# Two chained graph-attention blocks: packed edge counts, centred x into block 1, and the last shift added in PSUM

### What is the reference?

```python
def gat_conv(x, src, dst, W, a_src, a_dst, b):      # one of the heads
    h = x @ W
    e = leaky_relu(h @ a_src [src] + h @ a_dst [dst], 0.2)
    p = exp(e - segment_max(e, dst)[dst])
    alpha = p / segment_sum(p, dst)[dst]
    return segment_sum(h[src] * alpha, dst) + b

x = layernorm(x + block0(x))     # gat_conv 8 heads, elu, gat_conv 1 head
h1 = relu(layer_norm(gat_conv4(x)) * g1 + be1) + (x @ Wr1 + br1)
h2 = layer_norm(gat_conv1(h1)) * g2 + be2 + (h1 @ Wr2 + br2)
out = layernorm(x + h2)
```

### Which lines change?

The edges are counted with steps in place of ramps, so one difference gives the counts. Each one-hot column has only 128 places (the node's row in its tile), and its value tells the tile: plus 4096 for the upper, minus 1 for the lower. One product then holds both tiles' counts packed in one number, and VectorE unpacks them and adds the self loops. VectorE splits four chunks at the start, and the loads and lists of the opening are reordered. In all softmaxes the leaky score is formed first (ScalarE 0.2 times the score, VectorE the larger of the two), then the top and one exponential. The first conv2 products of head 0 start on the high part alone. In block 1 the products take x minus its mean, which is transposed and split before the root is known; the root's reciprocal scales the dot products, the features and the residual product (in PSUM, by ScalarE), and the residual's bias is added after that. Epsilon enters the statistics as a third group. GpSimd's additions of x and the shifts move behind more chunks. At the end the shift of the last 256 columns is added in PSUM before the last products, and the two halves of the last tile are scaled on VectorE and ScalarE and stored from two queues.

```diff
-FIRST = 2
+FIRST = 4
...
             sp.dma_start(raw[:, 0, 0:D], w1[:, 0, 0, :]).then_inc(single_loaded[0], 16)
             load_x(0)
+            sp.dma_start(edges[:, 0, :], src.rearrange("(p t) -> p t", p=P)).then_inc(edges_loaded, 16)
+            sp.dma_start(edges[:, 1, :], dst.rearrange("(p t) -> p t", p=P)).then_inc(edges_loaded, 16)
             sp.dma_start(raw[:, 0, D:2 * D], w1[:, 1, 0, :]).then_inc(raw_full[0], 16)
             load_x(1)
...
-                pool.wait_ge(eps_set, 1)
-                if n == 2:
-                    pool.wait_ge(eps_done, 1)
-                pool.tensor_tensor(ve[:, i:i + 1], mv[:, i, 1:2], eps_sums[:, i:i + 1] if n == 2 else eps_col[:, :],
-                                   ALU.add).then_inc(ve_done, 1)
-                pool.wait_ge(ve_done, NT * n + i + 1)
-                pool.tensor_tensor(rstd[:, i:i + 1], ve[:, i:i + 1], half[:, :], ALU.pow).then_inc(rstd_done, 1)
+                to = rstd0 if n == 0 else rstd
...
+            def leaks(a):
+
+                act.wait_ge(scores_bc, a + 1)
+                for i in range(NT):
+                    act.wait_ge(a_dst_done, before(a) + heads_of(a) * (i + 1))
+                    for k in range(heads_of(a)):
+                        at = s_at(a, k)
+                        act.activation(e1[:, first_head(a) + k, i, :], ps[:, at:at + N], ACT.Identity,
+                                       bias=a_d[:, pair(a, k, i)], scale=SLOPE).then_inc(leak_done, 1)
...
-                    for k in range(first_head(a), first_head(a) + heads_of(a)):
-                        c = 2 * k + i
-                        at = masked_at(a, k - first_head(a), i)
-                        act.activation(e1[:, k, i, :], at, ACT.Exp, bias=bias1[:, c:c + 1]).then_inc(e_done, 1)
-                        act.activation(at, at, ACT.Exp, bias=bias2[:, c:c + 1], scale=SLOPE).then_inc(e_done, 1)
+                for n, i in enumerate(order):
+                    act.wait_ge(masked, before(a) + heads_of(a) * (n + 1))
+                    for k in range(heads_of(a)):
+                        at = masked_at(a, k, i)
+                        act.activation(at, at, ACT.Exp, bias=top[:, pair(a, k, i)], scale=-1.0).then_inc(e_done, 1)
...
             projected_tile_hi(A_CONV2, 0)
             chunks_hi(0, 2)
-            act.wait_ge(a_dst_done, before(A_CONV2) + 2)
+            leaks(A_CONV2)
             projected_tile_hi(A_CONV2, 1)
             exps(A_CONV2, (0, 1))
...
+
+                lo, hi = NAT_PIECES[0]
+                act.wait_ge(mean_done, i + 1)
+                act.activation(x_sb[:, i, lo:hi], ps[:, NAT_AT[i] + lo:NAT_AT[i] + hi], ACT.Identity,
+                               bias=minus_mean[:, i:i + 1]).then_inc(wide_centred, 1)
+
...
             layer_norm(3, 0, x_sb[:, 0, :], y[0])
+            cols = OUT_HALVES[1]
+            act.wait_ge(half_centred, 1)
+            act.wait_ge(rstd_done, 3 * NT + 2)
+            act.activation(x_sb[:, 1, cols], centred_half, ACT.Copy, scale=rstd[:, 1:2]).then_inc(act_normed, 1)
+            act.wait_ge(act_normed, len(ON_ACT) + 1)
+            act.dma_start(out[P:N, cols], x_sb[:, 1, cols]).then_inc(stored, 16)
 
...
+            def count_edges():
+
+                for t in range(ET):
                     pe.wait_ge(hot_done, t + 1)
-                    if t < ACT_RAMPS:
-                        pe.wait_ge(ramp_act_done, NT + t + 1)
+                    if t < ACT_STEPS:
+                        pe.wait_ge(step_act_done, t + 1)
                     else:
-                        pe.wait_ge(ramp_dve_done, t - ACT_RAMPS + 1)
-                    for i in range(NT):
-                        last = pe.matmul(ps[:, COUNT_AT[i]:COUNT_AT[i] + N], hot(t, 1)[:, i * P:(i + 1) * P],
-                                         ramp(t), start=t == 0 and i == 0, stop=t == ET - 1, skip_group_check=True)
-                        if t == ET - 1:
-                            last.then_inc(counted, 1)
-
-            def count_loops():
-
-                pe.wait_ge(ident_cast, 1)
-                pe.wait_ge(ramp_act_done, NT)
-                for i in range(NT):
-                    pe.matmul(ps[:, COUNT_AT[i]:COUNT_AT[i] + N], ident_b, ramp(ET + i),
-                              start=False, stop=False, skip_group_check=True)
-
+                        pe.wait_ge(step_dve_done, t - ACT_STEPS + 1)
+                    last = pe.matmul(ps[:, STEPS_AT:STEPS_AT + 1 + N], hot(t), step(t), start=t == 0, stop=t == ET - 1)
+                last.then_inc(counted, 1)
...
+                return product(ACC, i, node_tile(zT_hi, c, i), node_tile(zT_lo, c, i), slot_hi(c), slot_lo(c),
+                               False, False, passes=passes)
+
+            pe.wait_ge(z_hi_done, 1)
+            for c in (0, 1):
+                chunk(2, c)
+                first_accumulate(c, 1, passes=FIRST_TWO)
             pe.wait_ge(z_lo_done, 1)
             clear_acc(0)
-
-            def rest_of_head(h, scores_at=1):
-                for c in range(CH):
+            for c in (0, 1):
+                first_accumulate(c, 1, passes=LAST_ONE)
+                first_accumulate(c, 0).then_inc(chunk_used, 1)
+
...
-            idle = WT_AT[0]
-            keep_warm(10, idle)
 
             def transpose_x1(i):
 
-                pe.wait_ge(x1_done, i + 1)
+                pe.wait_ge(wide_centred, i + 1)
                 for k in range(KD):
-                    at = X1T_AT[i] + k * P
+                    if k == X1T_PARTS[0]:
+                        pe.wait_ge(rest_centred, i + 1)
+                    at = X1T_AT[i][0] + k * P if k < X1T_PARTS[0] else X1T_AT[i][1] + (k - X1T_PARTS[0]) * P
...
             transpose_x1(0)
-            keep_warm(4, idle)
-
-            def wide_product(q, at, i, biased=False, passes=ALL):
+            keep_warm(2, PROJ)
...
+            def residual_bias(part, i):
+
+                pe.wait_ge(pick_set, 3)
+                pe.wait_ge(bias_row_done, 2)
+                pe.wait_ge(r_scaled, R_ORDER.index((part, i)) + 1)
+                to = 4 * BANK + i * HC + part * HW
+                pe.matmul(ps[:, to:to + HW], bias_pick[0:BIAS_ROWS, :], bias_rows[part],
+                          start=False, stop=True, skip_group_check=True).then_inc(r_done, 1)
...
             for i in range(NT):
                 for q in wr1b:
                     if i == 0 and q["k"] == 3:
                         aggregate_half(A_GAT1B)
+                    if i == 0 and q["k"] == 5:
+                        residual_bias(0, 0)
+                        residual_bias(0, 1)
...
+            pe.wait_ge(shift_added, 1)
             pe.wait_ge(r2_added, 1)
             for q in wr2[H1_PART:]:
                 r2_product(q, 1, piece=0).then_inc(chunk_used, 1)
...
                 for t in range(first, end):
-                    dve.tensor_scalar(hot(t, 1), iota_ps, edges_f[:, 1, t:t + 1], None, ALU.is_equal)\
+                    dve.tensor_scalar(hot(t), iota_ps[:, 1:1 + P], row_of[:, t:t + 1], weight_of[:, t:t + 1], ALU.is_equal, ALU.mult)\
                        .then_inc(hot_done, 1)
...
-                if not in_block0(a):
-                    dve.wait_ge(scores_bc, a + 1)
                 if is_gat1(a):
                     dve.wait_ge(h_lo1_done, 2 * late(a) + 2)
+                dve.wait_ge(leak_done, before(a) + NT * n)
+                for i in range(NT):
+                    for k in range(n):
+                        at = s_at(a, k)
+                        dve.tensor_tensor(masked_at(a, k, i), ps[:, at:at + N], e1[:, first_head(a) + k, i, :], ALU.max)\
+                           .then_inc(leaky_done, 1)
...
-                           .then_inc(masked, 1)
-                upto = before(a) + 2 * n
-                dve.wait_ge(masked, upto)
-                dve.wait_ge(a_dst_done, upto)
-                d, of = a_d[:, small(a)], small(a)
-                dve.scalar_tensor_tensor(cap1[:, of], top, -SLOPE, d, ALU.mult, ALU.add).then_inc(cap_done, 1)
...
+            for i in range(NT):
+                projected_lo(0, i)
+            dve.wait_ge(h_lo0_done, NT)
+            leaky_scores(0)
+
+            in_upper = ps[:, T_AT:T_AT + N]
+            in_lower = ps[:, COUNT_AT:COUNT_AT + N]
+            dve.wait_ge(sums_copied, 1)
+            dve.scalar_tensor_tensor(packed, step_sums[:, 0:N], -1.0, ps[:, STEPS_AT + 1:STEPS_AT + 1 + N],
+                                     ALU.mult, ALU.add).then_inc(packed_done, 1)
+            dve.wait_ge(packed_done, 1)
+            dve.tensor_scalar(in_upper, packed, PACK - 1.5, ROUND, ALU.add, ALU.add).then_inc(rounded, 1)
+            dve.wait_ge(rounded, 1)
+            dve.tensor_scalar(in_upper, in_upper, ROUND, 0.0, ALU.subtract, ALU.max).then_inc(unpacked, 1)
+            dve.wait_ge(unpacked, 1)
+            dve.tensor_tensor(in_lower, in_upper, packed, ALU.subtract).then_inc(unpacked, 1)
+            dve.wait_ge(unpacked, 2)
```

(109 more changed lines are left out.)

449 lines of the change are left out of this document (232 added, 217 removed).

### What did one profiled run look like?

The page is one execution under the profiler, slowest core; times in us unless marked ns, Lnnn a source line. Parts: engine busy times, 40 slices in busy tenths (PEclk is TensorE's granted clock), DMA queues, the critical chain, the costliest instruction groups (busy, mean ns, idle before and its releaser), DMA issues.

```text
span 371.1 us, 6198 instructions
## 1 busy us (share of the span) xinstructions
PE 355.4 (96%) x2104; PEld 304.1 (82%) x2104; DVE 219.4 (59%) x570; ACT 213.7 (58%) x373; POOL 247.6 (67%) x170
## 2 busy tenths in 40 slices
PE   7899979999999999999999999998988999999994
PEld 4788868888988988898898898897666788888883
DVE  3996766428328345543741923736776788763875
ACT  4996466756755664673765665565352667244601
POOL 2789619595866947849668595692268976397911
PEclk9999999999999999999999999999999999999999
DMA  7979936637637536754663752755073256436002
GB/s 250 320 244 262 389 128 197 224 95 250 178 96 257 184 134 180 241 172 126 215 239 98 251 174 91 241 188 204 0 219 134 90 165 193 165 94 242 8 0 85
DMA packets 24544, 65.15 MB, mean 176 GB/s; under 512 B 1952, under 2 KB 3024, under 8 KB 24528
## 3 DMA queue, kind: packets, MB, share of 16 engines
q1 hardware_dynamic: 20720, 55.19, 44.7%
q10 hardware_dynamic: 3808, 9.76, 8.8%
HBM read 64.15 MB, written 0.79 MB: 175 GB/s over the span
## 4 chain that ended last, share of the span: by engine, by line
PE 71%; ACT 7%; DVE 6%; issue 6%; POOL 5%; DMA 4%; SPq 0%; POOLq 0%; DVEq 0%; ACTq 0%
PE ps L918 52%; PE ps L1202 7%; PE ps L1003 6%; DMA raw<-in_L_gnn_W 4%; POOL ring_lo L364 3%; ACT ring_hi L351 2%; PE ps L982 1%; PE ps L1268 1%; PE ps L1036 1%; ACT rows_hc L689 1%; POOL ring_lo L380 1%; ACT z L689 1%; PE ps L968 1%; ACT am L689 1%; POOL x_sb L619 1%
## 5 line engine op out<-in xcount | busy, mean ns | idle before, releaser
L364 POOL TENSOR_TENSOR ring_lo<-raw,ring_hi 128x768 fp32r<-128x768 f32 x94 | 170.7, 1851 | 75.1 <-ACT ring_hi L351 75.0
L351 ACT ACTIVATE ring_hi<-raw 128x768 fp32r<-128x768 f32 x96 | 77.5, 851 | 35.2 <-PE ps L918 28.6
L380 POOL TENSOR_TENSOR ring_lo<-raw,ring_hi 128x512 fp32r<-128x512 f32 (+1 forms) x40 | 59.7, 1521 | 24.0 <-ACT ring_hi L373 23.9
L1402 DVE CUSTOM_DVE_ANT_0 e<-ps,att 128x768 f32<-128x768 f32 (+1 forms) x54 | 40.0, 796 | 51.3 <-PE ps L918 48.7
L918 PE MATMUL ps<-ring_hi,zT_hi 128*128 128x512 f32 (+1 forms) x256 | 69.4, 346 | 0.9 <-DVE zT_lo L1558 0.6
L918 PE MATMUL ps<-ring_lo,zT_hi 128*128 128x512 f32 (+1 forms) x256 | 67.4, 338 | 0.0
L918 PE MATMUL ps<-ring_hi,zT_lo 128*128 128x512 f32 (+1 forms) x256 | 67.2, 338 | 0.0
L918 PE MATMUL ps<-ring_hi,xT_hi 128*128 128x512 f32 x192 | 51.3, 343 | 2.3 <-POOL ring_lo L364 1.0
L918 PE MATMUL ps<-ring_lo,xT_hi 128*128 128x512 f32 x192 | 50.3, 339 | 0.0
L918 PE MATMUL ps<-ring_hi,xT_lo 128*128 128x512 f32 x192 | 50.2, 338 | 0.0
L918 PEld LDWEIGHTS ps<-ring_hi,zT_lo 128*128 128x128 f32 x256 | 43.2, 188 | 5.6
(11 more groups left out here) (163 smaller groups left out, 562.2 us busy)
## 6 DMA issues: line engine op xcount, KB each, us to landing
raw<-in_L_gnn_W SPq DMA_DIRECT2D x54, 768.0 KB, 4.4
raw<-in_L_gnn_Wr SPq DMA_DIRECT2D x8, 768.0 KB, 4.3
att<-in_L_gnn_a_src ACTq DMA_DIRECT2D x10, 384.0 KB, 4.6
att<-in_L_gnn_a_dst ACTq DMA_DIRECT2D x10, 384.0 KB, 5.4
raw<-in_L_gnn_W SPq DMA_DIRECT2D x4, 384.0 KB, 6.1
x_sb<-in_x SPq DMA_DIRECT2D x3, 256.0 KB, 5.7
rows_hc<-in_L_gnn_b SPq DMA_DIRECT2D x1, 512.0 KB, 6.3
rows_hc<-in_L_gnn_g SPq DMA_DIRECT2D x1, 512.0 KB, 7.2
```

Of the source, the lines that this page charges most:

```text
L351: eng.activation(slot_hi(c), raw_chunk(c), ACT.Copy).then_inc(hi_done, 1)
L364: eng.tensor_tensor(slot_lo(c), raw_chunk(c), slot_hi(c).bitcast(F32), ALU.subtract)\
L380: eng.tensor_tensor(ring_lo[:, q["ring_at"]:q["ring_at"] + w], raw[:, q["raw_group"], q["raw_at"]:q["raw_at"] + w], ring_hi[:, q["ring_at" ...
L1402: dve.tensor_tensor_reduce(junk[:, at:at + w], of[:, (k - first_head(a)) * w:(k - first_head(a) + 1) * w], att[:, half_at * row + k * w:ha ...
```

### How fast was the old version?

| what | value |
|---|---|
| median of three runs | 373.37 us |
| the profiled execution's own time | 373.22 us |
| its span | 371.1 us |
| TensorE (PE) busy | 355.4 us, 96% |
| VectorE (DVE) busy | 219.4 us, 59% |
| ScalarE (ACT) busy | 213.7 us, 58% |
| GpSimd (POOL) busy | 247.6 us, 67% |
| PE in 40 to 55 us of the span | 12.39 of 15.00 us busy |
| PE in 130 to 247 us | 117.00 of 117.00 us busy |
| PE in 266 to 271 us | 3.51 of 5.00 us busy |
| PE in 271 to 282 us | 9.99 of 11.00 us busy |
| PE in 357 to 371.1 us | 8.73 of 14.10 us busy |
| PE waits for x of tile 1 in block 1 | 1.0 us, once |
| PE waits for low parts of weight chunks from GpSimd | 1.0 us, twice |

### Faster or slower?

Faster: a run takes 2.5% less time than it did.

After the change the kernel takes 364.48 us (median of four runs, 364.27 to 364.58). Runs of the kernel before on the same chip have a median of 374.2 us (373.24 to 375.13). The ratio is 0.9748, with a 95% interval of 0.9717 to 0.978. On one later occasion the same two kernels stood at 365.03 and 372.8 us (ratio 0.9784, 0.9752 to 0.9816). So the change is worth 8 to 10 us. The two traces, whose executions took 373.22 and 364.43 us, have spans of 371.1 and 362.6 us: 8.5 us to account for (the other 0.3 us lie outside the spans).

The account below looks back on a forecast made before the run. The prediction took TensorE, busy for 96% of the span, to set the time. Gains of 3.8 (opening), 3.8 (join), 0.5 (last ELU) and 1.1 us (end) sum to 9.2 us, so 364.2 us, range 361.0 to 368.0.

Parts of the forecast that it names:

- opening: Start of the kernel: fewer counting matmuls, earlier weights of head 0 and a shorter wait behind them gain 3.8 us.
- Counting saves 3.9 us of TensorE: Opening: counting's 66 matmuls, about 7.5 us, become 32, so TensorE saves 3.9 us.
- The chain to the weights of head 0 becomes the limit; 2.5 us earlier: Opening: ScalarE's copied sums, then seven VectorE steps in place of three, limit; weights come 2.5 us earlier.
- Starting on the high part and moving one dot product takes 1.3 us of the 1.75 us wait: Behind head 0's weights: the 1.75 us wait for the first ELU pair's low part shrinks by 1.3 us.
- Most of a 0.8 us wait for the chunks is saved by VectorE's splitting: Opening: chunks now split by VectorE may save most of a 0.8 us wait.
- The last ELU of block 0 gives 0.5 us: End of block 0: its last ELU gains 0.5 us.
- The join gives 3.8 us: Between the blocks: 2.7 us less in front, 0.9 at tile 1, 0.6 before conv2; GpSimd may take 0.5 back: 3.8 us.
- way to slower: Longer softmax chain no longer fits beneath a head's products: 1.5 us in each of seven heads, about 376 us; slower 0.02.
- The end gives 1.1 us: Behind the last matmul: additions of 0.42 and 0.19 us with hand-over vanish, two stores issue side by side: 1.1 us.

### Why was the prediction right, and where it was not?

The measured 364.48 us lies 0.3 us from the forecast 364.2 and inside the range of 361.0 to 368.0, but that is partly chance. The forecast gain was 9.2 us; the traces have 8.5, and the medians gave 9.7 on one occasion and 7.8 on another. Two terms were too small, by 1.6 us (opening) and 0.2 us (last ELU), and 0.4 us in the heads were not forecast; against that, 2.9 us were missing: 2.2 us lost in block 1, 0.6 at the end and 0.2 at the join (rounded). The errors nearly cancel.

**The main cause.** TensorE is busy for 96% of the span before and after. The kernel became faster where TensorE lost work or waits: 5.4 us in the opening, of which the 34 fewer counting matmuls are 2.8 to 3.2 us (put back as matmuls on zeros, the kernel took 368.27 us against 365.03), and 3.6 us at the join of the blocks, of which the root's removal from the path is 1.6 to 1.9 us (with the root put back in front of the transposes it took 366.65 us). A dot product moved ahead in VectorE's list is another 0.8 us of the opening. Of the 9.0 us about 3.5 were not isolated by any run: the split chunks, the shorter softmax of head 0 and the rest of the join are read from the traces alone.

**"Counting saves 3.9 us of TensorE": nearly right.** It went from 7.13 to 3.53 us, so 3.6 us. The forecast scaled a row of 32 matmuls at 3.66 us, which holds the tail of the last one; from their first start to the next product it is 3.41 us.

**"The chain to the weights of head 0 becomes the limit; 2.5 us earlier": right in kind, mis-sized.** TensorE does wait for VectorE there, but only 0.68 us. VectorE finishes the weights at 38.19 us in place of 41.47, 3.3 us earlier, and TensorE takes them 3.64 us earlier, as it was 0.4 us late for them before. The seven VectorE steps of unpacking and masking ran from 32.02 to 35.1 us, and the softmax behind them took 3.1 us with one exponential per tile. This is the largest mis-sized term of the gain: 1.1 us at TensorE.

**"Starting on the high part and moving one dot product takes 1.3 us of the 1.75 us wait": the size holds at the wait, and the first half of the reason failed.** The first product behind the wait moved 5.1 us, 1.5 us more than the weights, and undoing either step brings about 0.75 us of that wait back. But with the start on the high part undone, the scores of head 2 came only 0.1 us later, while the dot product alone put back made them 0.77 us later. TensorE is not what limits that stretch: VectorE and ScalarE make the three ELU pairs in turn, and a start that TensorE gets earlier than them it waits for later. At the scores of head 2 the whole opening is 5.38 us ahead, against the 3.8 forecast: 3.64 us up to the weights of head 0 and 1.74 us behind them. The forecast took the later heads to run without a gap, but the kernel before also waited 0.52 us at the scores of head 1 and 0.62 us at 70.55 us of the span, both for the low part of an ELU pair; the second wait has no counterpart after the change.

**"Most of a 0.8 us wait for the chunks is saved by VectorE's splitting": right, with a new wait that was not seen.** The waits of 0.18 and 0.81 us for split chunks are gone; no run undoes the splitting alone. But the small load of block 0's first bias (24 KB) is now issued at 4.10 us in place of 1.75, as it stands behind ScalarE's first split in the list, and TensorE waits for it: 0.33 us in the first trace, 1.15 us when the same kernel was run again.

**"The last ELU of block 0 gives 0.5 us": right.** From the scores of head 7 to those of conv2 it is 0.73 us.

**"The join gives 3.8 us": right as far as the join goes, with a cost left out behind it.** From conv2's scores to the scores of block 1's first heads the kernel gained 3.64 us: 2.43 us of it from the first aggregation product to the first product of block 1 (forecast 2.7), 1.08 at tile 1 (0.9), and only 0.13 before conv2's weights (0.6). These parts of the forecast, less the 0.5 us that GpSimd's chunks might take back, make 3.7 and not 3.8. GpSimd's chunks took nothing back: TensorE has no wait for them in the trace after.

The step that the prediction put at nothing is the price of the new softmax order in block 1: TensorE waits 1.19 and 0.71 us for the softmax weights there, and the stretch with the two softmaxes is 2.0 us longer once the moved bias is taken out. The prediction named this mechanism only as its way to slower, in the heads of block 0. There it cost 0.6 us at head 1, whose weights come 7.42 us behind its scores in place of 6.82, and nothing in the five heads behind (151.60 us, all busy). It did not look at block 1, where the scores are two heads at a time and ScalarE's list had other work first. From the start of the scores to the last weights, the first two heads take 10.1 us in place of 9.4 and the last two 9.9 in place of 8.3. With the leaky scores moved ahead of the chunk splits, these became 9.6 and 8.3 us, the two waits fell to 0.67 us and zero, and the distance from these scores to those of GAT2 shrank by 0.38 us only, since VectorE's h1 came next. The first wait is also a matter of what TensorE has to do meanwhile: it reaches those weights 9.0 us behind the scores in place of 9.9, of which 0.66 us are the products of the bias that now stand elsewhere. That share is reckoned from the traces; no run puts the bias back. The loss has nothing to do with the join itself: with the root put back, so that the join was 1.9 us longer, the two waits kept their size (1.22 and 0.69 us).

**"The end gives 1.1 us": the step that failed is the pair of stores.** The addition (0.42 us) and GpSimd's addition with its hand-over (0.27 us by the starts of the root) went as forecast. The last 0.4 us, credited to two queues, did not come: the last store is issued 2.5 us behind the last matmul's start in place of 3.35 (at 368.8 us before), but the kernel ends 2.65 us behind that issue, where it was 2.3 us before. From issue to landing, the last store took 2.3 us beside another one, and each of the two before took 1.9 to 2.0 us. In all, 0.49 us.

The traces show why. In both, the data of the two stores (192 KB each) move within one stretch of 1.20 us at 328 GB/s, with the DMA engines 90% busy, and this stretch lies 0.81 us behind the first of the two issues (369.15 behind 368.34 us before, 360.60 behind 359.79 us after). The second store was issued before this stretch in both, with one queue as with two, and issuing it closer to the first gained nothing. The end of the kernel follows the first issue by 2.76 us before and 2.81 us after, and it is this first issue, 0.54 us nearer to the last matmul, that sets the gain.

The Trainium skill, on the page "DMA: Bandwidth & Descriptors", in the section "Anatomy of one DMA — SWDGE (gpsimd) path", gives about 2.0 us as the fixed cost of one DMA on the path from GpSimd, most of it the receipt from the target memory. These stores are issued from SyncE and ScalarE, and here 1.9 to 2.3 us are the whole time from issue to landing, the moving of 192 KB included, so the fixed part is smaller than that page's figure.

### What carries over to other kernels?

Where one engine is nearly always busy, its own removed work is the surest term; put the next chain's arrival beside it, as the gain ends where that chain arrives. When an early start or a reordering lets that engine begin sooner, look one or two hand-overs on: a start that its suppliers do not follow is given back (0.7 us here). When a chain of small steps is reordered everywhere, reckon it anew at each place where it stands: the new softmax order was hidden under the products in most heads of block 0, cost 0.6 us in one, and cost most of 2 us in block 1, where another engine's list had other work in front of it. Work that is moved away from a wait no longer fills it, so products that can stand anywhere, such as a bias, are best put where the busy engine would otherwise stand. Two stores at the end whose data fill the DMA engines are one transfer: bring the first issue forward, not the second.

### What did the runs show of the hardware that was not expected?

- The same kernel on the same data starts up to about 1 us later from trace to trace. What differs is when one small load of 24 KB lands: TensorE takes it at 9.43 us in the first trace, with a wait of 0.33 us, and at 10.49 us in the second, with a wait of 1.15 us and a span 0.8 us longer. It was issued at 4.10 and 4.62 us and took 5.3 and 5.8 us to land among the large loads.
- Two stores of 192 KB, issued 0.45 us apart from one queue or 0.16 us apart from two, move their data within the same 1.20 us at 328 GB/s, which lie 0.81 us behind the first issue.
- The products with 512 columns in block 1 start 0.229 us apart before the change and 0.233 us apart after it in the same part of the program (before, from 283 to 290 us; after, from 275.3 to 280.4 us), both at a granted clock of 1.00. Five heads of block 0 went the other way, from 152.04 us to 151.60 us with the same products, and take 151.5 to 151.6 us in the traces of all the kernels made from the changed one. No run here tells what sets this; it is left open.
